# GpSimd's two closing operations behind the gated sum, a tanh ahead of the second sigmoid, and loads of the originals issued first

**Profile.** One profiled execution on the slowest core, in us unless ns is written; L12 is line 12 of the kernel. 1 busy time (PEld: TensorE's weight loads), 2 busy tenths in 40 slices (PEclk: granted clock), 3 DMA queues, 4 the chain that ended last, 5 costly groups with the idle time before them and its releaser, 6 DMA issues. The chain is left out here.

```text
span 9907.5 us, 205121 instructions
## 1 busy us (share of the span) xinstructions
PE 9196.4 (93%) x69680; PEld 4172.8 (42%) x69680; DVE 8992.9 (91%) x8697; ACT 6596.9 (67%) x7136; POOL 1287.2 (13%) x1276
## 2 busy tenths in 40 slices
PE   6999999999999999999983999999999999999999
PEld 3444444444444444444431444444444444444443
DVE  6989989898898888988855999999999999999998
ACT  3554544455444444444421999999999999999998
POOL 0000000000000000000000332222222222222223
PEclk9999999999999999999986999999999999999999
DMA  3225655555555555554465444444444444444444
GB/s 107 68 76 156 174 150 159 154 163 168 153 155 157 163 163 154 159 163 136 134 199 179 117 119 116 117 116 116 117 115 117 116 116 117 116 117 117 116 117 103
DMA packets 719852, 1331.41 MB, mean 134 GB/s; under 512 B 106800, under 2 KB 457152, under 8 KB 719120
## 3 DMA queue, kind: packets, MB, share of 16 engines
q1 hardware_dynamic: 717392, 1322.55, 49.5%
q10 hardware_dynamic: 1792, 0.01, 0.0%
q0 software_dynamic: 64, 0.07, 0.0%
HBM read 817.67 MB, written 504.57 MB: 133 GB/s over the span
## 5 line engine op out<-in xcount | busy, mean ns | idle before, releaser
L1368 DVE SCALAR_TENSOR_TENSOR acc<-pbuf,dwc,acc 128x1024 f32<-128x1024 f32 x3072 | 3718.7, 1277 | 557.1 <-ACT acc L733 557.1
L877 PE MATMUL ps<-t0b,w 64*64 64x456 f32 x10656 | 2227.2, 547 | 379.9 <-DVE zb L1613 250.5
L877 PE MATMUL ps<-zb,w3h 64*64 64x456 f32 x10656 | 2215.0, 548 | 3.1 <-issue 3.1
L877 PE MATMUL ps<-zb,w 64*64 64x456 f32 x10656 | 2214.7, 543 | 0.0
L877 PE MATMUL ps<-t2b,w3t 64*64 64x456 f32 x10656 | 2189.4, 543 | 0.0
L1619 DVE SCALAR_TENSOR_TENSOR zb<-t1b,cur,zb 128x1368 f32<-128x1368 f32 x888 | 1776.2, 2000 | 0.0
L877 PEld LDWEIGHTS ps<-t0b,w 64*64 64x64 f32 x10656 | 829.0, 132 | 1630.0 <-issue 1607.3
L825 ACT ACTIVATE t2b<-ps,cur 128x1368 f32<-128x1368 f32 x888 | 1244.7, 1402 | 374.2 <-PE ps L877 372.2
L1613 DVE SCALAR_TENSOR_TENSOR zb<-xr,cur,ps 128x1368 f32<-128x1368 f32 x888 | 1448.7, 1631 | 42.1 <-PE ps L877 22.6
L809 ACT ACTIVATE t0b<-xr,cur 128x1368 f32<-128x1368 f32 x888 | 1346.5, 1516 | 72.4 <-POOL w3t L599 72.4
L877 PEld LDWEIGHTS ps<-zb,w 64*64 64x64 f32 x10656 | 873.7, 133 | 1095.8 <-issue 1094.3
(11 more groups left out here) (184 smaller groups left out, 10161.3 us busy)
## 6 DMA issues: line engine op xcount, KB each, us to landing
xr<-x_scratch SPq DMA_DIRECT2D x740, 342.0 KB, 4.9
x_scratch<-yxa SPq DMA_DIRECT2D x110, 1536.0 KB, 5.8
x_scratch<-yxb SPq DMA_DIRECT2D x220, 384.0 KB, 8.0
sxa<-in_x_dram SPq DMA_DIRECT2D x128, 512.0 KB, 5.3
v_scratch<-acc SPq DMA_DIRECT2D x512, 128.0 KB, 2.6
yxa<-in_x_dram SPq DMA_DIRECT2D x128, 512.0 KB, 6.4
va<-v_scratch SPq DMA_DIRECT2D x128, 512.0 KB, 7.4
xd<-x_scratch SPq DMA_DIRECT2D x740, 85.5 KB
```

Of the source, the lines that this page charges most:

```text
L877: return nc.tensor.matmul(o, l, r, start=start, stop=stop, **kw)
L1368: nc.vector.scalar_tensor_tensor(out=a, in0=pbuf[:, s, t, dy:dy + RB, dx:dx + W], scalar=dwc[:, t, TAPS[n]:TAPS[n] + 1], in1=a, op0=ALU.mu ...
```

**Timings so far.**

| | before |
|---|---|
| time, median of 3 | 9870.15 us (9862.78 to 9877.58) |
| the profiled execution | 9909.37 us, span 9907.5 us |
| PE busy | 9196.4 us (93%) |
| DVE busy | 8992.9 us (91%) |
| ACT busy | 6596.9 us (67%) |
| POOL busy | 1287.2 us (13%) |
| DMA queue 1 | 49.5% of 16 engines' span |

**Computes.**

```python
def _logits_cumulative(logits, ms, bs, fs):
    for i in range(4):                      # filters 1 -> 3 -> 3 -> 3 -> 1 per channel
        logits = jnp.einsum('cof,cfn->con', jax.nn.softplus(ms[i]), logits) + bs[i]
        if i < 3:
            logits = logits + jnp.tanh(fs[i]) * jnp.tanh(logits)
    return logits
...
lower = _logits_cumulative(xq - 0.5, ms, bs, fs)
upper = _logits_cumulative(xq + 0.5, ms, bs, fs)
sign = jax.lax.stop_gradient(-jnp.sign(lower + upper))
likelihood = jnp.abs(jax.nn.sigmoid(sign * upper) - jax.nn.sigmoid(sign * lower))
likelihood = jnp.maximum(likelihood, 1e-6)
...
x = x + likelihood                          # xq is the group norm of x
```

**Modification.** SyncE: the load of xd is issued first in an iteration, with a wait of its own for the res that used the buffer; the load of xr and the store follow. GpSimd: dif of iteration m also waits until the gated sum of side 0 of iteration m+3 (the last VectorE operation of that iteration) is done. ScalarE: t0 of the next iteration's side 0 comes ahead of the second sigmoid.

```diff
@@ sync, group
                 for it in bodies(gi):
                     n = gi * NIT + it
+                    if place(gi, gp, it - 3) is not None and it - 3 < NIT:
+                        if place(gi, gp, it - 5) is not None:
+                            sp.wait_ge(res_all, n - 4)
+                            sp.nop(nofuse=True)
+                        r, i = row_at(it - 3)
+                        load_xd(r, i, 1 - it % 2)
                     if place(gi, gp, it + 2) is not None and it < NIT:
...
                         store(r, i, 1 - it % 2)
-                    if place(gi, gp, it - 3) is not None and it - 3 < NIT:
-                        r, i = row_at(it - 3)
-                        load_xd(r, i, 1 - it % 2)
@@ gpsimd
             def fin(gi, it):
                 m = gi * NIT + it
                 pool.wait_ge(sig_done, m * 2 + 2)
+                if not isinstance(m, int) or m + 3 < NG * NIT:
+                    pool.wait_ge(h1_done, m * 2 + 7)
                 ge(pool, lik_done, m)
@@ scalar, body
-                if fin3:
-                    fin_sigmoid(n - 3, 1, 1 - par)
                 if wn is not None:
...
                     t0(n + 1, 0, i % 3, xr_count(gi + (it + 1) // NIT, i), wn)
+                if fin3:
+                    fin_sigmoid(n - 3, 1, 1 - par)
```

**Outcome.** Run time went down by 0.94%.

The changed kernel takes 9780.83 us (median of 4 runs, 9779.43 to 9786.73) where the kernel before takes 9873.86 us: ratio 0.9906, 95% interval 0.9889 to 0.9923. It is faster, by 0.9%, a third of the forecast 297 us.

What follows compares the result with a forecast made beforehand. VectorE was taken to set the second layer's pace at 10.05 us an iteration. Gated sums shorter by 0.77 us, with three engines meeting, gave 9.38 us: 0.67 us saved in 444 iterations, 297 us, so 9573 us, range 9525 to 9680.

Steps and rivals of the forecast that it cites:

- forecast 297 us: Whole kernel: the total saving, 0.67 us in each of 444 iterations of the second layer.
- GpSimd holds up the gated sum: Second layer, VectorE: contention with GpSimd's lik adds 0.83 us to one sum of a pair, 2.46 us against 1.63.
- VectorE's operations with an operand in PSUM (hl, neq, zb<-xr) don't slow beside GpSimd: Second layer: GpSimd's delayed dif and lik, about 2.4 us, fit beside some 3.3 us of these VectorE operations.
- The slower kernel of about 10190 us: Second layer: hl, hl and neq slow beside GpSimd, 1.5 us an iteration against 0.77 gained; chance of slower 0.04.
- TensorE, ScalarE and VectorE meet near 9.3 us an iteration: Second layer: TensorE's own work is 9.42 us or a little less, ScalarE's 9.2, so three engines meet near 9.3.
- the tanh ahead of the second sigmoid: Second layer, ScalarE: the new order hands TensorE its input 0.5 us sooner.
- So three engines meet near 9.3 us, and I take 9.38 us: Second layer: the iteration falls from 10.05 to 9.38 us, 0.67 us saved in each.
- The reordered loads had slack before and add nothing: SyncE's new order of loads: they had slack in the kernel before, so the gain from it is nothing.
- the whole 0.77 us that the gated sums lose: Second layer, VectorE: two sums an iteration fall from a mean of 2.013 to 1.63 us, all on the path.

**Why the change gave 93 us and not 297.**

**The main cause.** The second layer's iterations came to hang on SyncE, which issues all loads and stores one after the other. In the changed kernel a group of six iterations takes 58.75 us, of which SyncE spends 53.49 us in 66 issues and nearly all the rest in the 0.1 to 0.3 us between its batches; the compute engines could do the group in 6 x 9.28 = 55.7 us. So VectorE's final sum, res, waits 197 us (from 5600 to 9500 us) for a late store, and an iteration takes 9.80 us. With the same bytes moved in 46 issues a group and nothing else altered, the kernel took 9580.86 us, and those waits were gone, though each merged store landed later after its issue (3.7 us against 1.4 us). With the loads and stores issued in their old order it took 9777.83 us, so it is their number and not their order.

**That GpSimd holds up the gated sum (VectorE's zb<-t1b,cur,zb), and that GpSimd's new wait frees it: right.** The sum's mean fell from 2.013 to 1.643 us, and with GpSimd's wait taken out of the changed kernel the time went to 9918.16 us. The Trainium skill, page "SBUF — State Buffer", section "Who interferes with whom", has a VectorE instruction with two SBUF inputs contend with a GpSimd instruction that reads SBUF, by an exclusive lock, where the order of issue decides who waits. The traces agree, in both orders: with GpSimd's product lik first the sum took 2.46 us for 1.63, with the sum first lik took 2.39 us for 1.16.

**That VectorE's operations with an operand in PSUM (hl, neq, zb<-xr) don't slow beside GpSimd: right.** While GpSimd's two operations ran beside them, hl went from 0.680 to 0.686 us, neq from 0.677 to 0.683 and zb<-xr from 1.631 to 1.633. The slower kernel of about 10190 us, which needed them to slow, didn't come.

**That TensorE, ScalarE and VectorE meet near 9.3 us an iteration: right for these three.** Undisturbed iterations of the changed kernel take 9.28 us, and the kernel with fewer issues 9.31 us throughout, 9580.86 us in all against the forecast 9573.

**That the tanh ahead of the second sigmoid is a help beside the main one: right in kind, sized too small.** The forecast gave it 0.5 us sooner for TensorE and no share in the gain of its own. In the kernel with fewer issues, putting the old order back cost 198 us, 0.45 us in each of 444 iterations, though the gated sum stayed at 1.637 us. TensorE and ScalarE form a closed cycle of 9.7 us with the sigmoid in it. Without it most of the gain stays behind: with the old order of ScalarE, GpSimd's wait brought the kernel with fewer issues only from 9785.33 to 9778.69 us. The other way round, the tanh first without GpSimd's wait and with all 66 issues gave the 9918.16 us above; with 46 issues that was not run.

**The step that failed: "So three engines meet near 9.3 us, and I take 9.38 us", with "The reordered loads had slack before and add nothing".** The forecast put the whole 0.77 us that the gated sums lose on the path, down to the work of TensorE, ScalarE and VectorE, and left a fourth engine, SyncE, out of the sum; for its slack it gave no row. The trace of the kernel before showed how little there was: in a group of 60.26 us SyncE issued 66 transfers in 54.83 us, and nearly every gap between batches was only 0.1 to 0.3 us. The changed kernel's group, without the excess of its one longer gap, needs 58.2 us, so at most 60.26 - 58.2 = 2.1 us a group were to be had, an estimate of 0.34 us an iteration or some 150 us in 444. The waits that the trace names for SyncE, 78.4 us in 388 iterations, come to 0.20 us an iteration or 90 us. Either is far from 297; the measured gain is 93 us. (The traced execution of the kernel before took 9909.37 us, 35 us above its median, and so shows somewhat more room than there was.) The queue's 49.5% in the profile before is the share of the engines that move bytes, not of SyncE that issues. The Trainium skill, page "Perfetto Trace Analysis", section "What "DMA-bound" means", lists the issuing engine's sequencer as a limit apart from the DMA engines, seen where its track is solid with DMA slices; the SyncE rows here agree, at 53.49 us of issues in 58.75.

**A second thing missed, in an experiment.** I expected fewer issues to do nothing for the kernel before; it went to 9785.33 us. There the gated sum meets only the end of GpSimd's first operation and lik waits for it, where before it waited for lik. What makes the two engines meet so stays open; lik also waited for the sum with unmerged issues, in the kernel without GpSimd's wait, and there the sum took 2.55 us and nothing was gained.

**What to carry to other kernels.**

Before you price a shorter operation on the busiest engine, write down every engine's work for one iteration, the issuing queue's as well: count its issues, take the mean of one (0.81 us here) and add the gaps between batches. The gain ends at the next of these and at the longest closed cycle between engines, whichever is longer. A low share of the DMA engines says nothing on that: it was 0.48 here while SyncE was full. And here, with SyncE full, merging transfers brought 200 us and changing their order nothing.

**What the runs showed that I had not expected.**

- The cost of a transfer to SyncE is that of an issue, and it doesn't grow with the size: four issues of a load of xd take 3.21 us, and the same rows in two issues 1.74 us. One issue of xd for 16 rows takes a median of 0.62 us, one for 5 rows 0.79 us and one for all 21 rows 0.81 us.
- GpSimd's waits are as real as VectorE's: its w3t<-diag,cur, 0.31 us before, took 1.64 us on average in the changed kernel, where it meets a gated sum (8020.31 to 8022.01 us). It comes once a group, and GpSimd, busy 1099.93 of 3900 us, has the time. The contention isn't gone, it has moved to an engine off the path.
- Two engines that contend can settle at different points and stay there: the same GpSimd and VectorE code gave gated sums of 2.013 us on average, with lik held up in 17 of 388 iterations, and of 1.841 us, with lik held up in all 400, with only SyncE's issues altered.
